# First loads of a decoder layer spread over two issuing queues, and its order of work written anew

## The chip, the cores and the metric

The kernel runs on the 8 cores of one Trainium2 chip. Each core has five engines that run their own instruction streams and meet only at semaphores: TensorE (PE, matrix multiply, with its weight loads shown as PEld), VectorE (DVE), ScalarE (ACT), GpSimd (POOL) and SyncE (SP, which here only issues transfers). Sixteen DMA engines per core move the data. The batch of 32 items is split into 4 items a core, and the cores never talk to each other. The time is the device time of the slowest core in microseconds, the median of the runs shown.

## The reference, cut to what matters

x and the context are (32, 128, 128) in float32: 32 items of 128 tokens of 128 features.

```python
x = x + attn(layernorm(x))          # own layernorm inside, 16 heads of 8, causal window of 32,
                                    # output projection, plus its own residual
x = x + cross(layernorm(x), ctx)    # 16 heads, q = layernorm(x), k = v = ctx
x = x + ffn(layernorm(x))           # gate and up 128 -> 512, relu(g)**2 * u, down 512 -> 128,
                                    # activations rounded to 8 bits a token, weights to -1, 0, 1
```

So each item passes three stages (self attention, cross attention, feed forward), and within each stage scores, a softmax and products follow each other.

## The kernel before

The kernel is written per engine by hand. Each engine has a set of named steps, and one list, `ORDER_TEXT` (L56), gives the order in which all steps stand; `run` (L153) walks it once for every engine and emits the steps that this engine knows. A word is `step.item.part`: `s1.0` and `s1.0.1` are the two halves of item 0's near scores. An engine takes its own steps strictly in this order, so the list decides what stands behind a waiting instruction. Steps of different engines wait for each other by semaphores.

Setup works on two groups, `GROUPS = [(0, 1), (1, B)]` (L51): group 0 is item 0 alone, group 1 is items 1 to 3. For each group the statistics of x (`sstats`, DVE L965 to L974) and a power on POOL (`spow`, L384) give z (`z`, L979), which PE turns (`zT`, L814) and ACT scales out to `xnT` (`xn`, L528), with the layernorm's weights out of `w1`. From `xnT` PE projects keys, queries (`kp`, `qp`, L824) and values (`v`, L836). The first weights `w1` (query, key and value weights, gamma and beta) and x come by the loads at the top of SP's stream. `w2` holds all other weights, `c_kT` and `c_kn` are the context in two layouts.

In the self attention of an item PE writes a mask (`s1m`, L669, out of `strip`, which ACT copies into three more row groups at L521 in step `aconst.0.1`), the near scores (`s1`, L691), then subtracts the maxima that DVE took (`smax`, L992; `sneg`, L702), turns the exponentials (`sT`, L712) and multiplies by the values (`spv`, L725). `wcross` (L844) is a small product for the means of the weights, behind DVE's `wsum` (L937), which waits for `w2`. The cross attention (`c1`, `c2`, `cneg`, `cpv`) and the feed forward (`xqT`, `gate`, `up`, `hT`, `dn`, then `y` on DVE at L1118 and the store) follow. `shift` (L1076) is DVE's step ahead of an item's feed forward products.

`warm` (L799 to L806) is a PE matmul of 512 columns of zeros by zeros into the bank `pv`; no result uses it. There are 17 of them as `warm.0` and 4 as `warm.3`. The first of `warm.0` waits for the zeros, and the `warm.3` wait until ACT has taken the last cross product out of `pv`.

Of the kernel before, what the change touches and what calls it, by code (L numbers as in the profile page):

```python
# [57 lines left out]
fill.0.4 z.0 warm.0.5 sstats.1 warm.0.6 spow.1 warm.0.7 fill.0.3 zT.0 warm.0.8 xn.0 warm.0.9 sbase.0.1 kp.0 aconst.0
v.0 s1m.0 qp.0 km.0 warm.0.10 qc.0 vtake.0 warm.0.11 s1.0 s1.0.1 sbase.0.2 ctx.0 z.1 zT.1 smax.0.1 smax.0 xn.1
warm.0.12 warm.0.13 sneg.0.1 sexp.0.1 fill.0.1 kp.1 sneg.0 kc.1 fill.0.5 sexp.0 km.1 wsum.0 qp.1 sT.0.1 km.2 qc.1  # L60
wcross.0 s1m.1 wmean.0 s1.1 s1.1.1 smax.1 vtake.0.1 stake.0.1 sT.0 v.1 kstack.0 stake.0 vtake.1 sneg.1 smax.1.1
sexp.1 sbase.1 sbase.1.1 spv.0 ctx.0.1 sneg.1.1 spv.0.1 ctx.0.2 vtake.1.1 ctx.0.3 sT.1 s1m.2 s1.2 snorm.0 kstack.0.1
sOn.0 s1.2.1 sexp.1.1 km.3 v.2 fill.0.2 stake.1 sbase.1.2 sT.1.1 vtake.2 smax.2.1 sneg.2.1 warm.0.14 sonT.0 smax.2
sP.0 sneg.2 vtake.2.1 x1.0 v.3 stake.1.1 spv.1 spv.1.1 xstats.0 xpow.0 sexp.2.1 xq.0 sexp.2 snorm.1 xhi.0 s1m.3 s1.3
s1.3.1 sT.2.1 xrest.0 vtake.3 smax.3.1 vtake.3.1 sOn.1 xmid.0 sT.2 xlow.0 sonT.1 sneg.3.1 smax.3 sP.1 x1.1 stake.2.1
qT.0 xstats.1 wround.0 sneg.3 stake.2 spv.2 ctx.0.4 spv.2.1 sexp.3.1 kstack.0.2 snorm.2 xpow.1 sexp.3 xq.1 sT.3.1
qtake.0 stake.3.1 sT.3 c1.0 cmax.0 sOn.2 warm.0.15 stake.3 warm.0.16 cmax.0.1 sonT.2 xhi.1 c2.0 xrest.1 sP.2 cneg.0
qtake.0.1 cneg.0.1 c1.0.1 spv.3 spv.3.1 x1.2 xstats.2 xmid.1 xlow.1 qT.1 cexp.0.1 wround.0.1 c2.0.1 cmax.0.3 xpow.2
cexp.0 cneg.0.3 qtake.1 cmax.0.2 snorm.3 cneg.0.2 c1.1 xq.2 cexp.0.3 cexp.0.2 cmax.1 xhi.2 xrest.2 sOn.3 cpv.0 c2.1
sonT.3 cneg.1 cmax.1.1 sP.3 cneg.1.1 wround.0.2 x1.3 qtake.1.1 xmid.2 xstats.3 cexp.1.1 c1.1.1 xlow.2 cpv.0.1 cexp.1  # L70
ctake.0 cmax.1.3 qT.2 c2.1.1 xpow.3 cOT.0 cneg.1.3 wround.0.3 qtake.2 wround.0.4 cmax.1.2 cnorm.0 cneg.1.2 c1.2
qtake.2.1 xq.3 wround.0.5 cexp.1.3 cpv.1 cexp.1.2 cpv.1.1 c2.2 cmax.2 x2.0 cmax.2.1 c1.2.1 fstats.0 xhi.3 xrest.3
ctake.1 cmax.2.2 cneg.2.1 xmid.3 cneg.2 centre.0 xlow.3 cexp.2.1 cOT.1 qT.3 cmax.2.3 cnorm.1 cexp.2 fpow.0 c2.2.1
fmax.0 x2.1 qtake.3 great.0 fstats.1 cneg.2.2 cneg.2.3 cexp.2.2 cexp.2.3 c1.3 wround.0.6 centre.1 cmax.3.1 fmax.1
fpow.1 cpv.2 qtake.3.1 cpv.2.1 c2.3 ctake.2 cneg.3.1 inv.0 shift.0 xqT.0 cmax.3 cOT.2 c1.3.1 great.1 xqtake.0
cnorm.2 cneg.3 cmax.3.3 cexp.3.1 gate.0 c2.3.1 cexp.3 x2.2 relu.0 cmax.3.2 fprod.0 fstats.2 cneg.3.2 up.0 square.0
cexp.3.2 inv.1 cneg.3.3 cexp.3.3 centre.2 cpv.3 fpow.2 shift.1 gated.0 xqT.1 fmax.2 great.2 cpv.3.1 ctake.3 inv.2
wround.0.7 xqtake.1 cOT.3 hmax.0 gate.1 relu.1 up.1 shift.2 fprod.1 xqT.2 warm.3 warm.3.1 hgreat.0 xqtake.2 cnorm.3
hinv.0 x2.3 gate.2 fstats.3 fpow.3 up.2 square.1 relu.2 square.2 centre.3 hfac.0 fmax.3 gated.1 warm.3.2 great.3
fprod.2 fprod.3 inv.3 shift.3 hshift.0 gated.2 wround.0.8 xqT.3 xqtake.3 hmax.1 gate.3 hmax.2 relu.3 hgreat.1  # L80
warm.3.3 hT.0 hgreat.2 hinv.1 hinv.2 hfac.1 square.3 htake.0 hshift.1 up.3 gated.3 hfac.2 dn.0 hshift.2 hT.1 hT.2
# [1083 lines left out]
```

## Time and profile before

| | us |
|---|---|
| time before, median of 3 runs | 67.58 (67.48 to 67.61) |
| the profiled execution's own time | 67.45 |
| its span on the slowest core (7) | 65.5 |
| spans of all cores | 63.7 to 65.5 |
| PE busy on core 7 | 56.5 (86%) |
| DVE, ACT, POOL busy on core 7 | 46.0, 44.1, 38.2 |

The span is the time from a core's first to its last instruction. The profiled execution took 1.95 us more than the span of its slowest core, which lies around the program. Busy time on PE is modelled (matmuls overlap), so the chain of waits and the timeline tell more than the share.

### The profile page before, as it was taken

How to read it: one execution, taken by the hardware profiler on the slowest of the kernel's cores; microseconds unless marked ns; L12 is line 12 of the kernel's file. 1: busy time of each engine (PE TensorE's matmuls, PEld its weight loads, DVE VectorE, ACT ScalarE, POOL GpSimd, SP SyncE). 2: the span in 40 equal slices, each digit the busy share in tenths (PEclk: the TensorE clock that was granted, in tenths of full speed). 3: DMA queues.
4: the chain of work that ended last, by engine and by line, in shares of the span. 5: the costliest groups of instructions: out<-in, count | busy, mean ns of one | idle time of the engine just before them, and what ended most of it. 6: DMA issues, size and time to landing. Idle time of an engine off the chain costs nothing.

```text
span 65.5 us, 2401 instructions; the slowest of 8 cores (63.7 to 65.5 us)
## 1 busy us (share of the span) xinstructions
PE 56.5 (86%) x955; PEld 34.7 (53%) x955; DVE 46.0 (70%) x145; ACT 44.1 (67%) x94; POOL 38.2 (58%) x87
## 2 busy tenths in 40 slices
...
DMA packets 2314, 3.02 MB, mean 46 GB/s; under 512 B 256, under 2 KB 1920, under 8 KB 2304
## 3 DMA queue, kind: packets, MB, share of 16 engines
...
q8 instruction: 7, 0.11, 0.7%
...
## 4 chain that ended last, share of the span: by engine, by line
PE 70%; DVE 13%; POOL 5%; issue 5%; ACT 2%; DVEq 0%
PE bank_pv L806 10%; PE bank_p L691 8%; PE bank_p L712 6%; PE bank_b L725 4%; DVE c_neg L999 4%; PE bank_p L765 3%; PE bank_c L836 3%; PE bank_a L864 3%; PE bank_p L702 3%; PE bank_p L757 3%; PE bank_a L898 3%; PE bank_pv L786 3%; POOL xc L499 2%; PE bank_b L824 2%; PE bank_p L669 2%
## 5 line engine op out<-in xcount | busy, mean ns | idle before, releaser
L999 DVE TENSOR_REDUCE c_neg<-bank_p 128x4 bf16<-128x512 f32 x16 | 10.4, 684 | 0.7 <-PE bank_p L744 0.7
L806 PE MATMUL bank_pv<-zeros 128*128 128x512 bf16 x21 | 8.4, 511 | 1.2 <-DVE zeros L922 1.2
L593 ACT ACTIVATE c_exp<-bank_p 128x512 f32<-128x512 f32 x16 | 8.8, 596 | 0.5 <-PE bank_p L765 0.2
L992 DVE TENSOR_REDUCE s_neg<-bank_p 128x8 bf16<-128x512 f32 x8 | 5.2, 686 | 3.7 <-PE bank_p L691 3.6
L691 PE MATMUL bank_p<-s_km,s_q 32*32 32x256 f32 x128 | 5.3, 383 | 0.4 <-PE bank_p L691 0.2
L587 ACT COPY s_pT<-bank_p 128x512 f32<-128x512 f32 x8 | 4.5, 590 | 1.6 <-PE bank_p L712 1.4
L765 PE MATMUL bank_p<-ident_b,c_neg 128*128 128x128 bf16 x64 | 5.4, 220 | 0.1
L577 ACT COPY c_q<-bank_a 128x512 bf16<-128x512 bf16 x8 | 4.7, 596 | 1.0 <-PE bank_a L864 0.9
L786 PE MATMUL bank_pv<-c_exp,c_v 128*18 128x128 f32 x128 | 5.1, 275 | 0.3
L712 PE MATMUL bank_p<-ident,s_exp 128*128 128x128 f32 x32 | 4.9, 281 | 0.0
L446 POOL TENSOR_TENSOR c_qrest<-c_qn,c_qslots 128x128 f32<-128x128 f32 x4 | 1.7, 427 | 5.1 <-ACT c_qslots L560 5.1
L582 ACT ACTIVATE s_exp<-bank_p 128x512 f32<-128x512 f32 x8 | 4.6, 607 | 0.1
L765 PEld LDWEIGHTS bank_p<-ident_b,c_neg 128*128 128x128 bf16 x64 | 3.9, 98 | 1.1 <-DVE c_neg L999 0.3
L712 PEld LDWEIGHTS bank_p<-ident,s_exp 128*128 128x128 f32 x32 | 3.5, 141 | 1.3 <-issue 1.0
L806 PEld LDWEIGHTS bank_pv<-zeros 128*128 128x128 bf16 x21 | 2.6, 127 | 3.0 <-issue 1.6
L412 POOL TENSOR_TENSOR s_km<-s_k,head_mask 128x512 f32<-128x512 f32 x3 | 3.1, 1038 | 1.5 <-ACT s_k L542 1.5
L552 ACT COPY s_v<-bank_c 64x192 f32<-64x192 f32 x8 | 2.6, 328 | 1.7 <-PE bank_c L836 1.6
L786 PEld LDWEIGHTS bank_pv<-c_exp,c_v 128*18 128x18 f32 x128 | 2.9, 97 | 1.5 <-issue 0.6
L757 PE MATMUL bank_p<-c_q,c_k 48*128 48x128 bf16 x64 | 3.2, 219 | 0.5 <-ACT c_exp L593 0.5
L691 PEld LDWEIGHTS bank_p<-s_km,s_q 32*32 32x32 f32 x128 | 1.7, 103 | 2.7 <-PE bank_p L691 1.8
L744 PE MATMUL bank_p<-c_k,c_q 48*128 48x128 bf16 x64 | 3.2, 218 | 0.0
L725 PE MATMUL bank_b<-s_v,s_pT 128*32 128x18 f32 x256 | 3.1, 187 | 0.0
...
## 6 DMA issues: line engine op xcount, KB each, us to landing
...
```

The lines of the kernel that those rows point to most:

```text
L577: nc.scalar.copy(c_q[:, g, i * n:(i + 1) * n, :], view[:, i * n:(i + 1) * n, :])\
L582: nc.scalar.activation(s_exp[:, g, i, :], bank[f"p1{i}"][:], ACT.Exp, scale=SCALE)\
L593: nc.scalar.activation(c_exp[:, g % 2, i, :], bank[name][:], ACT.Exp, scale=SCALE)\
L691: last = mm(columns[block_(b)], s_q[group(r), g * S + b * WINDOW:g * S + (b + 1) * WINDOW], s_km[group(r), g, :, first_key(b):first_key(b) ...
L712: last = tr(bank[f"p2{i}"][:, at], s_exp[:, g, i, at], ident[:])
L725: last = mm(bank["b"][block_(b), pair * VC:pair * VC + PAIR], s_pT[:, g, i, first:first + WINDOW], s_v[:, g, first_key(b) // WINDOW, pair, :],
L757: mm(bank[f"p2{odd}"][:, j * S:(j + 1) * S], c_k[half(h), h // 2, g * S:(g + 1) * S], c_q[half(h), g, h // 2, :], start=(j == 0), stop=Fal ...
L765: last = mm(bank[name][:, j * S:(j + 1) * S], c_neg[:, g, n:n + 1].to_broadcast([128, S]), ident_b[:], start=False, stop=True, skip_group_ ...
L786: last = mm(bank["pv"][VC * j:VC * j + PAIR, two * S:(two + 1) * S], c_v[:, g].rearrange("p h c -> p (h c)")[:, first:first + PAIR], cross ...
L806: mm(bank["pv"][:], zeros[:, 0:128], zeros[:], start=True, stop=True, skip_group_check=True)
L992: V.tensor_reduce(s_neg[:, g, i * 2 * HPC:(i + 1) * 2 * HPC], bank[name][:].rearrange("p (j k) -> p j k", k=NEAR), AX.X, ALU.max, negate=T ...
L999: V.tensor_reduce(c_neg[:, g, i * HPC:(i + 1) * HPC], bank[name][:].rearrange("p (j k) -> p j k", j=HPC), AX.X, ALU.max, negate=True).then ...
```

## The change

The load of `w1` leaves SP's stream and becomes the first instruction of ACT's. On SP the load of the other items' x follows the load of item 0's x at once. Then SP waits until item 0's x has landed, and only then issues `c_kT`, `w2` and `c_kn`. The list of the order is written anew; it has 19 `warm.0` in place of 17, 13 `warm.3` in place of 4, and nothing else is added or removed.

```diff
             sp.dma_start(x_in[:, 0:GROUPS[0][1], :], x[:, 0:GROUPS[0][1], :]).then_inc(x_first, 16)
-            sp.dma_start(w1[:], w_first).then_inc(w1_in, 16)
             sp.dma_start(x_in[:, GROUPS[0][1]:B, :], x[:, GROUPS[0][1]:B, :]).then_inc(x_others, 16)
+            sp.wait_ge(x_first, 16)
             sp.dma_start(c_kT[:], ctx_t).then_inc(kT_in, 16)
...
         def _(act):
 
+            nc.scalar.dma_start(w1[:], w_first).then_inc(w1_in, 16)
             act.wait_ge(consts_set, 1)
...
-warm.0 const.0 const.0.1 const.0.2 warm.0.1 sstats.0 spow.0 warm.0.2 sbase.0 hmask.0 aconst.0.1 warm.0.3 warm.0.4
+sstats.0 fill.0.4 warm.0 const.0 warm.0.1 warm.0.2 warm.0.3 const.0.1 warm.0.4 const.0.2 spow.0 z.0 warm.0.5
```

PE at the start of the program, before: item 0's z is turned, then two `warm`, the key projection, the values (L836), the mask (L669), the query projection, two `warm`, all 32 score matmuls of item 0 (L691), and only then the z of the other items (L814 x3).

```order
L806 MATMUL bank_pv<-zeros 128x512 x8
L814 MATMUL bank_a<-ident,z 128x128
L806 MATMUL bank_pv<-zeros 128x512 x2
L824 MATMUL bank_b<-xnT,w 128x128
L836 MATMUL bank_c<-w,xnT 64x64 x6
L669 MATMUL bank_p<-strip,ident_b 32x512 x8
L824 MATMUL bank_a<-xnT,w 128x128
L806 MATMUL bank_pv<-zeros 128x512 x2
L691 MATMUL bank_p<-s_km,s_q 32x256 x16
L814 MATMUL bank_a<-ident,z 128x128 x3
L806 MATMUL bank_pv<-zeros 128x512 x2
L702 MATMUL bank_p<-s_neg,ident_b 128x512
```

The same place now (lines are two further down).

```order
L808 MATMUL bank_pv<-zeros 128x512 x8
L816 MATMUL bank_a<-ident,z 128x128
L808 MATMUL bank_pv<-zeros 128x512
L826 MATMUL bank_b<-xnT,w 128x128
L826 MATMUL bank_a<-xnT,w 128x128
L838 MATMUL bank_c<-w,xnT 64x64 x6
L671 MATMUL bank_p<-strip,ident_b 32x512 x8
L693 MATMUL bank_p<-s_km,s_q 32x256 x8
L816 MATMUL bank_a<-ident,z 128x128 x3
L693 MATMUL bank_p<-s_km,s_q 32x256 x8
L808 MATMUL bank_pv<-zeros 128x512
L826 MATMUL bank_b<-xnT,w 128x384
```

The turn of the others' z moved from behind item 0's scores to between their halves, three `warm` left this stretch, and the others' key projection stands ahead of the first `sneg`. Further on, before item 1's scores, the values of item 1 (L836) now come first and `wcross` (L844) comes after item 1's scores.

ACT at the start of the program, before.

```order
L511 ACT_TABLE_LOAD
L511 ACTIVATE table_scrap<-minus_half 128x1
L521 COPY strip<-strip 32x256 x3
L528 ACTIVATE xnT<-bank_a,w 128x128
L517 CAST ident_b<-ident 128x128
L535 COPY s_q<-bank_a 128x128
L552 COPY s_v<-bank_c 64x24x8
```

ACT at the same place now.

```order
L511 DMA w<-in_w_first 128x386
L513 ACT_TABLE_LOAD
L513 ACTIVATE table_scrap<-minus_half 128x1
L530 ACTIVATE xnT<-bank_a,w 128x128
L519 CAST ident_b<-ident 128x128
L523 COPY strip<-strip 32x256 x3
L537 COPY s_q<-bank_a 128x128
L554 COPY s_v<-bank_c 64x24x8
```

The load stands first, and the three copies of the mask's strip moved from ahead of `xnT` to behind it, between it and the copy of the queries.

PE in the feed forward of the last items, before, from the turn of item 2's rounded activations (L871) on.

```order
L871 MATMUL bank_a<-ident,xr 128x128
L806 MATMUL bank_pv<-zeros 128x512 x2
L879 MATMUL bank_a<-wq,xqT 128x512
L887 MATMUL bank_c<-wq,xqT 128x512
L806 MATMUL bank_pv<-zeros 128x512
L871 MATMUL bank_a<-ident,xr 128x128
L879 MATMUL bank_p<-wq,xqT 128x512
L806 MATMUL bank_pv<-zeros 128x512
L898 MATMUL bank_a<-ident,hidden 128x128 x4
L887 MATMUL bank_p<-wq,xqT 128x512
L907 MATMUL bank_c<-wq,hT 128x128 x4
L898 MATMUL bank_a<-ident,hidden 128x128 x4
```

The same place now.

```order
L873 MATMUL bank_a<-ident,xr 128x128
L808 MATMUL bank_pv<-zeros 128x512 x2
L881 MATMUL bank_a<-wq,xqT 128x512
L808 MATMUL bank_pv<-zeros 128x512 x3
L889 MATMUL bank_c<-wq,xqT 128x512
L808 MATMUL bank_pv<-zeros 128x512
L873 MATMUL bank_a<-ident,xr 128x128
L881 MATMUL bank_p<-wq,xqT 128x512
L889 MATMUL bank_p<-wq,xqT 128x512
L900 MATMUL bank_a<-ident,hidden 128x128 x4
L808 MATMUL bank_pv<-zeros 128x512
L909 MATMUL bank_c<-wq,hT 128x128 x4
```

Three `warm` now stand between item 2's gate and up products where none stood, one moved from behind item 3's gate product to behind the first turn of the hidden values, and six more follow further down, among the remaining turns and down products.

## Rows read from the trace of the kernel before

**Rows 1.** Spans and clocks: core, its span, its mean granted TensorE clock.

```profile
core 5: 63.8 us, clock 0.999
core 6: 64.3 us, clock 0.961
core 7: 65.5 us, clock 0.944
```

**Rows 2.** Chain of waits, core 7, in order of time: start us, us, what.

```profile
11.24 0.88 PE bank_b L824 x2
...
12.34 0.65 PE bank_a L824 x2
12.98 0.44 PE bank_p L712 x4
...
13.88 0.68 PE bank_p L691 x16
...
15.85 0.50 PE bank_c L836 x12
...
21.33 0.22 PE bank_pv L806
...
37.81 0.27 DVE c_rs L1008
```

**Rows 3.** Timeline, core 7: start us, us, engine, line, instruction, [idle before <-releaser].

```profile
0.79 0.38 SPq L328 DMA_DIRECT2D x_in<-in_x  x1
...
1.24 0.41 SPq L329 DMA_DIRECT2D w<-in_w_first  x1
...
1.70 0.42 SPq L330 DMA_DIRECT2D x_in<-in_x  x1
...
2.77 0.29 DVE L965 BATCH_NORM_STATS2 s_bn<-x_in 128x6 f32<-128x128 f32 x1 [0.52 <-DMA x_in<-in_x]
...
3.06 1.26 ACT L521 COPY strip<-strip 32x256 bf16<-32x256 bf16 x3 [0.77 <-POOL strip L343]
...
5.26 0.46 ACT L528 ACTIVATE xnT<-bank_a,w 128x128 f32<-128x128 f32 x1 [0.94 <-PE bank_a L814]
5.62 0.29 ACT L517 CAST ident_b<-ident 128x128 bf16<-128x128 f32 x1
5.63 0.68 DVE L965 BATCH_NORM_STATS2 s_bn<-x_in 128x6 f32<-128x128 f32 x3 [1.07 <-DMA x_in<-in_x]
...
7.19 0.41 PE L669 MATMUL bank_p<-strip,ident_b 32*32 32x512 bf16 x8
...
7.77 0.86 DVE L979 TENSOR_SCALAR z<-x_in,s_mv,s_rstd 128x128 f32<-128x128 f32 x3 [0.38 <-POOL s_rstd L384]
...
8.46 1.44 PE L691 MATMUL bank_p<-s_km,s_q 32*32 32x256 f32 x32
...
9.84 0.55 PE L814 MATMUL bank_a<-ident,z 128*128 128x128 f32 x3
...
10.03 1.29 DVE L992 TENSOR_REDUCE s_neg<-bank_p 128x8 bf16<-128x512 f32 x2 [1.41 <-PE bank_p L691]
...
10.42 0.67 ACT L528 ACTIVATE xnT<-bank_a,w 128x384 f32<-128x384 f32 x1 [1.89 <-PE bank_a L814]
```

**Rows 4.** Timeline of DVE, core 7: last `shift` and last `y`.

```profile
54.21 0.29 DVE L1076 TENSOR_SCALAR xr<-xc,f_small 128x128 f32<-128x128 f32 x1
...
63.14 0.35 DVE L1118 SCALAR_TENSOR_TENSOR y_out<-bank_p,h_small,x 128x128 f32<-128x128 f32 x1 [0.59 <-PE bank_p L907]
```

**Rows 5.** The same two of core 5.

```profile
53.66 0.29 DVE L1076 TENSOR_SCALAR xr<-xc,f_small 128x128 f32<-128x128 f32 x1
...
61.42 0.35 DVE L1118 SCALAR_TENSOR_TENSOR y_out<-bank_p,h_small,x 128x128 f32<-128x128 f32 x1 [0.49 <-PE bank_p L907]
```

**Rows 6.** Windows of PE, core 7: stretch, us, PE busy, granted clock, DMA share, GB/s.

```profile
56.00:58.00 2.00, 1.76 (x7) 0.50 0.00 0
```

**Rows 7.** Waits of core 2: engine and line, waited for, us, times, longest.

```profile
ACT xnT L528 <- DMA w<-in_w_first: 1.1, 1, 1.1
```

More of the change, by code:

```diff
@@ L56 @@
 ORDER_TEXT = """
-warm.0 const.0 const.0.1 const.0.2 warm.0.1 sstats.0 spow.0 warm.0.2 sbase.0 hmask.0 aconst.0.1 warm.0.3 warm.0.4
[L58 to L81, printed above, removed]
@@ L82 @@
-htake.1 hmax.3 dn.1 y.0 store.0 hgreat.3 hinv.3 hfac.3 htake.2 hshift.3 y.1 store.1 hT.3 htake.3 dn.2 y.2 dn.3 y.3
-store.2 store.3
+sstats.0 fill.0.4 warm.0 const.0 warm.0.1 warm.0.2 warm.0.3 const.0.1 warm.0.4 const.0.2 spow.0 z.0 warm.0.5
+warm.0.6 warm.0.7 zT.0 sstats.1 hmask.0 fill.0.3 xn.0 warm.0.8 fill.0.5 kp.0 km.0 spow.1 ctx.0 qp.0 v.0 aconst.0
+aconst.0.1 qc.0 s1m.0 z.1 ctx.0.1 s1.0 vtake.0 zT.1 s1.0.1 xn.1 vtake.0.1 warm.0.9 smax.0 kp.1 sneg.0 smax.0.1 qp.1
+kc.1 sexp.0 kstack.0 km.1 sneg.0.1 v.1 sbase.0 wsum.0 sT.0 sexp.0.1 sbase.0.1 qc.1 vtake.1 s1m.1 s1.1 ctx.0.2 km.2
@@ new lines @@
+s1.1.1 smax.1 km.3 fill.0.2 vtake.1.1 ctx.0.3 sT.0.1 stake.0 sbase.1 wcross.0 warm.0.10 sneg.1 smax.1.1 stake.0.1
+v.2 sbase.0.2 sneg.1.1 wmean.0 wround.0 warm.0.11 spv.0 spv.0.1 wround.0.1 sexp.1 s1m.2 s1.2 vtake.2 sexp.1.1 s1.2.1
+snorm.0 smax.2 sOn.0 sonT.0 sT.1 vtake.2.1 sT.1.1 stake.1 sneg.2 smax.2.1 sexp.2 sP.0 sneg.2.1 x1.0 warm.0.12
+xstats.0 sexp.2.1 fill.0.1 warm.0.13 spv.1 stake.1.1 s1m.3 xpow.0 s1.3 sbase.1.1 xq.0 xhi.0 spv.1.1 xrest.0 xmid.0
+snorm.1 s1.3.1 kstack.0.1 xlow.0 sT.2 sbase.1.2 sOn.1 smax.3 warm.0.14 sonT.1 sT.2.1 stake.2 sneg.3 smax.3.1 sP.1
```

19 lines of the change are left out of this document (added).

## Prediction, made before the changed kernel had run

> **What bounds the kernel now.** I read the spans first: they reach from 63.8 on core 5 to 65.5 us on core 7, and the long ones go with a low mean clock [rows 1]. So two things set the time, the program itself and how long TensorE keeps its full clock on the worst core. Then I read the chain of waits, and the timeline of the slowest core at its start and its end. From item 1's scores at 13.88 up to 37.81, where DVE first enters it, the chain is PE but for hundredths of a microsecond: projections, turns, scores and values follow each other [rows 2]. There the moment at which PE becomes continuous decides, and it hangs on the start: the statistics of item 0 start at 2.77, its `xnT` at 5.26, its scores at 8.46, its first maxima at 10.03, and the others' `xnT` only at 10.42, after ACT sat 1.89 us idle for the turn at 9.84 [rows 3]. That turn was not late because its z was late: z of the others was done at 7.77 + 0.86 = 8.63. The 32 score matmuls of item 0 (1.44 us) stood in front of it on PE. This is the one clear waste of the start.
>
> In the last third DVE and POOL steps set the pace, PE is sparse, and the clock falls. From the last `shift` to the last `y` core 7 needs 63.14 - 54.21 = 8.93 us, core 5 needs 61.42 - 53.66 = 7.76 us [rows 4, 5]. The instructions are the same, 1.17 us apart: core 5 had a mean clock of 0.999, core 7 ran at 0.50 between 56 and 58, which is 1.2 GHz in place of 2.4 [rows 1, 6]. Up to the last `shift` the two are only 0.55 us apart.
>
> **The loads.** SP's first three issues stand 0.46 us apart (0.79, 1.24, 1.70) [rows 3]. Taking `w1` out moves the issue of the others' x from 1.70 to 1.24. `xnT`, which needs `w1`, was released by PE's turn at 5.26, not by the load, so an earlier `w1` is worth nothing on core 7; on a core like 2, where the load did end that wait [rows 7], it is worth a few tenths. The others' x was in at 5.63, 3.93 us after its issue. Now it has 0.46 us less of SP ahead and the three large loads no longer on its heels. I take 5.0, between 5.17 (only the issue moves) and 3.2 (as quick as item 0's x, 1.98 us from issue to statistics). The later loads start when item 0's x is in, near 2.8 in place of 2.16, so up to 0.6 us later. What waits for the largest of them is `wsum` on DVE; it is followed by item 1's maxima, not needed before 14.4, and PE's `wcross` no longer stands ahead of item 1's scores. I cost these 0.6 us at nothing; the cover is gone when `w2` lands after 12.6, and from there each us costs one.
>
> First the row: the step from one SP issue to the next is 0.46 us, and that is what the second queue saves the others' x [rows 3]. The Trainium skill's page DMA: Bandwidth & Descriptors (section Issuing engines are not separate DMA queues) says that loads started by different engines run on the same 16 DMA engines and interleave, and that a second issuer saves only issue time. By this rule the landing would be 5.17, by my value 5.0, and the sum the same, since either is in time (below).
>
> What the move does to item 0's own x is not in the trace: `w1` now starts at the same moment, not 0.46 us later. Lower bound 0. Upper bound: item 0's x lands as late after its issue as `w1` did at most, 5.26 - 1.24 = 4.0 us, so at 4.8 in place of 2.77, 2.0 us later. I take 0.2, near the low end, since a head start of 0.46 us is all that it loses.
>
> **The start, step by step** (core 7, without that 0.2). `xnT` at 5.26, the identity's copy at 5.62 for 0.29, so until 5.91. Here the new order costs something: the three strip copies (1.26 us) lay in ACT's idle time at 3.06 and now stand behind `xnT`, until 7.17. PE's mask (0.41) waits for them: until 7.6; the query copy fits beside it. Item 0's first scores start at 7.6 against 8.46, which four `warm` and the old place of the query projection had pushed back. Half of the scores 0.72: 8.3. The others' turn needs z, which before was done 8.63 - 5.63 = 3.0 us after the landing, so now at 8.0 and in time; any landing up to 5.3 is. Turn 0.55: 8.9. Second half 0.72: 9.6. Maxima start at 9.7 against 10.03. The others' `xnT` (0.67) runs beside the second half, 9.0 to 9.7, against 10.42. Then on PE: `warm` 0.22, keys 0.88, `sneg` 0.22 (512 columns like a `warm`), queries 0.65, `sneg` 0.22, values of item 1 0.50, first turn 0.44, mask 0.41 [rows 2, 3]. Sum 3.54: item 1's scores start at 13.1 against 13.88, 0.8 earlier, and the values of item 1 are done, which stood at 15.85 for 0.50. That is a lead of 1.3 in PE work, less a little for `wcross`, which now comes later: 1.2. Ends: 0.3 (only the maxima's gain survives) and 1.5 (lead of the others' `xnT`, 10.42 - 9.0).
>
> **The middle.** The same matmuls in another order, and nine `warm` between here and the cross attention where three stood: six more at 0.22 are 1.3 us of PE [rows 2]. The pieces of the chain from 13.88 to 37.81, each at the shortest duration that its kind has there, add to 21.6 of 23.9 us, so some 2 us of short waits hide in PE's modelled ends. Fillers that lie in them cost 0, fillers that don't cost 1.3 in all. I take 0.1, because the new list puts most of them right before or behind a `sneg`, a turn of `s_o` or an output product, steps whose input comes from DVE or ACT.
>
> **The tail.** Nine more `warm` at 0.22 are 2.0 us of PE, but in core 7's last 9 us PE waits ahead of most of its products. Right ahead of an awaited product each can cost up to 0.22; I take 0.1 in all, between 0 and 2.0. Their return is the clock. Ahead of core 7's fall stood the sparse stretch from item 2's gate product to item 3's; three fillers more stand in it now. I expect that fall to go: 1.17 us [rows 4, 5]. A late fall, as core 6 had it (64.3 us with a clock of 0.961 against 63.8 [rows 1]), may stay, since only a single filler stands there between two groups of products. It costs 0.5, and one of eight cores is enough to have it, so I count 1.17 - 0.5 = 0.67.
>
> **Sum**, against the profiled execution's 67.45: - 1.2 start, + 0.2 item 0's x, + 0.1 fillers in the middle, + 0.1 in the tail, - 0.67 clock = 65.98. That execution stands 0.13 below the median of 67.58, so the forecast as a median is 66.1, a gain of 2.2%. The rivals' times below are medians too.
>
> **Rivals.**
> *The clock stays full everywhere* (0.17): the late fall goes too, 66.1 - 0.5 = 65.6. For it: 13 fillers in place of 4. Against: few of them where core 6 fell.
> *The clock falls as before* (0.17): the start gains, the tail doesn't: 66.1 + 0.67 = 66.8. For it: the stretch ahead of the first `warm.3` has no filler now either.
> *The lead melts in the middle* (0.13): DVE and ACT (46.0 and 44.1 us busy) set the pace there and not PE, so that only 0.3 of 1.2 is left: 66.1 + 0.9 = 67.0, with fillers that cost, up to 67.9. For it: an order made anew can put a step behind a wait that this trace doesn't show. Against: the chain of before has only PE there [rows 2].
> *The change doesn't do what it says* (0.06): the others' x lands at 5.63 as before. Then z is done at 8.63 and the turn starts at 8.7 in place of 8.3, with the second half of item 0's scores behind it: 66.1 + 0.4 = 66.5.
> *Slower than before: item 0's x shares with `w1`* (0.10). Place: the DMA engines from 0.8 us on. Price: one for one, since statistics, z, turn, `xnT`, mask and scores hang on this landing, and now all later loads too. It decides from 1.7 us of delay on (67.58 - 66.1 + 0.2), a landing at 4.4; at the bound of 2.0 the time is 66.1 - 0.2 + 2.0 = 67.9. Against: SP's queue had `w1` 0.46 us behind and still served item 0's x in 1.98 us. The Trainium skill's page DMA: Bandwidth & Descriptors (section Queues, rings and completion order) says that each DMA engine goes round-robin between the queues that have work, a packet at a time, so that item 0's x would no longer be served ahead of `w1`. No row here has two queues at work on loads.
>
> **How the numbers follow.** The forecast has 0.37. From 65.6, less 0.5 for a lead at its upper end and no delay of item 0's x, to 67.0 with 0.4 for fillers that cost, only the slower rival and the far ends are left out: range 65.1 to 67.4. About 0.2% (0.13 us) is what a measurement of this kernel can tell from no change. Faster: forecast, full clock, clock as before, no earlier landing, and most of the melting lead, together 0.84; same 0.05 and slower 0.11 from the sharing rival and the melting one's upper end.
>
> **What would show each step.** The others' turn between the halves of item 0's scores, near 8.3 to 8.6; first `xnT` near 5.3 to 5.5, released by PE; the strip copies right behind it until 7.2 to 7.4; item 1's scores at 13.1 to 13.3; `wsum` not waiting past 12.6. The last `shift` of the slowest core near 53.4, and from there 8.4 us to the last `y`, 7.9 where the clock holds. First statistics after 4.0 would prove the sharing rival; a lead of 1 us at item 1 that is gone at item 3, the melting one. A stretch below full clock before 50 us would be a case that I have not priced and would make the prediction wrong.

## The result and the profile after: slower by 5.9%

| | before | after |
|---|---|---|
| median of 4 runs each, us | 67.53 (66.72 to 67.61) | 71.31 (71.24 to 71.45) |
| the profiled execution's own time | 67.45 | 71.31 |
| spans of the cores | 63.7 to 65.5 | 67.8 to 69.6 |

The ratio is 1.059, interval 1.051 to 1.067. The forecast was 66.1 with a range of 65.1 to 67.4, and the sign was wrong. Some executions of any kernel fall in a slower state of the chip: the ratios below compare executions of the faster state alone, the medians are of all runs, and where a ratio is missing there were too few fast ones for an interval.

The spans and clocks after, the view of [rows 1]: core, its span, its mean granted clock.

```profile
core 0: 69.6 us, clock 1.000
...
core 3: 69.1 us, clock 0.995
core 4: 67.8 us, clock 0.950
...
core 6: 67.9 us, clock 0.950
```

No core is left at 64. And this time a low clock goes with the shortest spans, which is the first thing to explain.

Timeline of core 0, the slowest, the view of [rows 3]: start us, us, engine, line, instruction, [idle before <-releaser].

```profile
0.79 0.40 ACTq L511 DMA_DIRECT2D w<-in_w_first  x1
...
1.24 3.59 PE L808 MATMUL bank_pv<-zeros 128*128 128x512 bf16 x8 [1.24 <-DVE zeros L924]
1.24 0.41 SPq L330 DMA_DIRECT2D x_in<-in_x  x1
...
3.58 0.29 DVE L967 BATCH_NORM_STATS2 s_bn<-x_in 128x6 f32<-128x128 f32 x1 [1.34 <-DMA x_in<-in_x]
...
5.03 1.19 DVE L981 TENSOR_SCALAR z<-x_in,s_mv,s_rstd 128x128 f32<-128x128 f32 x1 [0.69 <-POOL s_rstd L385]
5.08 1.06 POOL L379 MEMSET s_v<- 128x1152 f32 x1
5.29 0.93 DVE L967 BATCH_NORM_STATS2 s_bn<-x_in 128x6 f32<-128x128 f32 x3
...
6.36 0.45 PE L816 MATMUL bank_a<-ident,z 128*128 128x128 f32 x1 [1.53 <-DVE z L981]
6.61 0.63 PE L808 MATMUL bank_pv<-zeros 128*128 128x512 bf16 x1
...
6.92 0.46 ACT L530 ACTIVATE xnT<-bank_a,w 128x128 f32<-128x128 f32 x1 [4.20 <-PE bank_a L816]
...
7.58 1.26 ACT L523 COPY strip<-strip 32x256 bf16<-32x256 bf16 x3
...
8.48 1.16 POOL L422 TENSOR_TENSOR c_krest<-c_kT,c_kparts 128x512 f32<-128x512 f32 x1
...
8.94 1.29 DVE L981 TENSOR_SCALAR z<-x_in,s_mv,s_rstd 128x128 f32<-128x128 f32 x3
...
9.82 1.08 PE L693 MATMUL bank_p<-s_km,s_q 32*32 32x256 f32 x16
10.82 0.90 PE L816 MATMUL bank_a<-ident,z 128*128 128x128 f32 x3
...
12.80 1.29 DVE L994 TENSOR_REDUCE s_neg<-bank_p 128x8 bf16<-128x512 f32 x2 [2.57 <-PE bank_p L693]
```

Three things stand in it. The statistics of item 0 start 0.81 us later than in [rows 3] (3.58 for 2.77). Its z, recorded from 5.03, ends at 6.22, 0.08 us behind the end of POOL's memset (5.08 + 1.06 = 6.14), where before it took 0.35 us; z of the others ends 0.43 us later than its 0.86 us of [rows 3] would make it. And TensorE is slow: a filler (a `warm` matmul, 512 columns) takes 0.63 us, the turn of the others' z 0.90 for 0.55, and sixteen of item 0's score matmuls take 1.08, where the prediction counted 0.72.

The statistics of the others at 5.29 show no wait for a load: they stand right behind item 0's z in VectorE's order. Their x was in well before, 3.0 us after its issue at 1.24, so at 4.2 (DMA issues of core 0: queue, size, us from issue to landing):

```profile
x_in<-in_x SPq DMA_DIRECT2D x1, 192.0 KB, 3.0
x_in<-in_x SPq DMA_DIRECT2D x1, 64.0 KB, 2.8
```

PE's slowness is the lower level, 1.2 GHz in place of 2.4. Core 0 prints a granted clock of 1.00 throughout, but on core 4 the same durations stand beside a recorded 0.50. Windows of core 4: stretch, length, busy time of PE, PEld, DVE, ACT and POOL, granted clock, DMA share, GB/s.

```profile
8.00:9.00 1.00, 0.65 (x20) 0.44 (x18) 1.00 (x2) 0.95 (x4) 0.92 (x2) 0.81 1.05 270
9.00:10.00 1.00, 1.00 (x24) 0.34 (x16) 1.00 (x3) 0.14 (x1) 0.58 (x1) 0.50 0.66 202
...
15.00:16.00 1.00, 1.00 (x9) 0.25 (x9) 0.22 (x1) 0.19 (x2) 1.00 (x2) 0.78 0.00 0
16.00:17.00 1.00, 1.00 (x24) 0.76 (x22) 0.00 (x0) 1.00 (x3) 0.91 (x4) 1.00 0.00 0
```

The fillers of the same core, inside that stretch and behind it (timeline of PE):

```profile
12.16 0.61 PE L808 MATMUL bank_pv<-zeros 128*128 128x512 bf16 x1
...
19.11 0.38 PE L808 MATMUL bank_pv<-zeros 128*128 128x512 bf16 x1
```

So 0.38 us is a filler at the full level and 0.61 to 0.63 one at the lower. Read by that measure, all eight cores start low, before and after. Before, all eight were full by 7.3 us. After, cores 4 and 6 became full near 6 us, fell back at about 8.6 and 8.2 (worked out from the clock of the window 8:9) and rose again between 15 and 15.5; the other six did not rise until 16 to 17 us. The mean of 0.950 on cores 4 and 6 is this fall; the six that were worse off print 1.000 or 0.995, as if nothing were recorded until a first change.

Chain of waits of core 0, beside [rows 2]: start us, us, what.

```profile
13.09 1.49 PE bank_b L826 x2
...
18.14 0.54 PE bank_p L693 x16
```

The others' key projection takes 1.49 us for 0.88, and item 1's scores start at 18.14, which was 13.88. Last `shift` and last `y` of core 0, beside [rows 4, 5]:

```profile
59.45 0.29 DVE L1078 TENSOR_SCALAR xr<-xc,f_small 128x128 f32<-128x128 f32 x1
...
67.21 0.35 DVE L1120 SCALAR_TENSOR_TENSOR y_out<-bank_p,h_small,x 128x128 f32<-128x128 f32 x1 [0.37 <-PE bank_p L909]
```

7.76 us, what core 5 had before at its full clock: the tail's clock holds, on this core and on the other seven (7.75 to 7.77). The whole loss lies before item 1's maxima, and one subtraction shows it. From the start of item 1's maxima to the end of the span it is 63.8 - 14.71 = 49.1 us on core 5 before, and 68.2 - 19.04 = 49.2 on core 1 after. Core 0 has 50.2; 0.79 of the difference is one pause of PE in the middle of 64 products, at a place where core 1 has none, which nothing in the profile releases (core 1 of the kernel before has one of 0.82 us near 13 us, so such pauses are not the new order's own):

```profile
37.86 0.25 PE L727 MATMUL bank_b<-s_v,s_pT 128*32 128x18 f32 x5 [0.79 <-issue]
```

### The profile page after: what moved, and what is told of

Its sections match the earlier page's. It is cut to its first block, busy times and chain, and to the rows that moved or that the text cites. A ratio compares the mean times of both kernels' runs of the same rounds, so it can differ in the third digit from the quotient of the medians.

```text
span 69.6 us, 2415 instructions; the slowest of 8 cores (67.8 to 69.6 us)
## 1 busy us (share of the span) xinstructions
PE 57.8 (83%) x958; PEld 35.5 (51%) x966; DVE 46.3 (67%) x145; ACT 44.0 (63%) x94; POOL 38.2 (55%) x87
## 2 busy tenths in 40 slices
DMA packets 2315, 3.04 MB, mean 44 GB/s; under 512 B 256, under 2 KB 1920, under 8 KB 2304
## 4 chain that ended last, share of the span: by engine, by line
PE 51%; DVE 18%; POOL 15%; issue 6%; DMA 4%; ACT 1%; POOLq 1%; DVEq 0%; ACTq 0%
PE bank_p L693 8%; PE bank_p L714 5%; DVE c_neg L1001 5%; PE bank_b L727 4%; DMA x_in<-in_x 4%; PE bank_p L704 3%; PE bank_c L838 3%; PE bank_pv L808 3%; PE bank_b L826 3%; PE bank_a L826 2%; POOL f_rstd L472 2%; PE bank_p L671 2%; POOL xc L500 2%; PE bank_p L746 2%; PE bank_a L816 2%
## 5 line engine op out<-in xcount | busy, mean ns | idle before, releaser
L808 PE MATMUL bank_pv<-zeros 128*128 128x512 bf16 x26 | 9.9, 465 | 1.3 <-DVE zeros L924 1.2
L693 PE MATMUL bank_p<-s_km,s_q 32*32 32x256 f32 x128 | 6.1, 442 | 0.3 <-PE bank_p L693 0.3
L808 PEld LDWEIGHTS bank_pv<-zeros 128*128 128x128 bf16 x32 | 3.5, 114 | 4.2 <-issue 2.5
L530 ACT ACTIVATE xnT<-bank_a,w 128x128 f32<-128x128 f32 (+1 forms) x2 | 1.1, 564 | 6.1 <-PE bank_a L816 6.1
L443 POOL TENSOR_TENSOR c_rstd<-c_var,minus_half 128x1 f32<-128x1 f32 x4 | 2.2, 548 | 3.9 <-DVE c_var L961 3.9
L452 POOL TENSOR_TENSOR c_qslots<-c_qrest,c_qslots 128x128 bf16<-128x128 f32 x4 | 1.7, 426 | 4.5 <-ACT c_qslots L562 4.5
L727 PEld LDWEIGHTS bank_b<-s_v,s_pT 128*32 128x32 f32 x256 | 2.8, 111 | 2.3 <-issue 1.3
L704 PE MATMUL bank_p<-s_neg,ident_b 128*128 128x512 bf16 x8 | 3.6, 445 | 0.1
```

The source lines that it names most:

```text
L693: last = mm(columns[block_(b)], s_q[group(r), g * S + b * WINDOW:g * S + (b + 1) * WINDOW], s_km[group(r), g, :, first_key(b):first_key(b) ...
L704: mm(bank[f"p1{i}"][:], ident_b[:], s_neg[:, g, i * 2 * HPC:(i + 1) * 2 * HPC].unsqueeze(2).to_broadcast([128, 2 * HPC, NEAR]), start=Fals ...
L727: last = mm(bank["b"][block_(b), pair * VC:pair * VC + PAIR], s_pT[:, g, i, first:first + WINDOW], s_v[:, g, first_key(b) // WINDOW, pair, :],
L808: mm(bank["pv"][:], zeros[:, 0:128], zeros[:], start=True, stop=True, skip_group_check=True)
```

## The experiments

Theory: TensorE idles ahead of its first turn, stays at its lower level or falls back to it, and does everything up to item 1's scores at nearly half speed. What makes it idle is item 0's x (late, because a second queue is at work) and z (held up by POOL). Rivals: the lateness itself is the loss, and the level only goes with it; the new order is slower in itself; the loss lies in the tail or the middle.

| label | what it is | median us | ratio (interval) | item 1's maxima start | spans, profiled run |
|---|---|---|---|---|---|
| | before | 67.53 | 1 | 14.69 to 15.45 | 63.7 to 65.5 |
| | after | 71.31 | 1.059 (1.051 to 1.067) | 18.41 to 19.74 | 67.8 to 69.6 |
| e1 | new order, old loads | 70.54 | 1.047 (1.043 to 1.051) | 15.23 to 18.92 | 64.7 to 68.3 |
| e2 | old order, new loads | 70.98 | 1.052 (1.045 to 1.059) | 15.27 to 15.76, and 19.50 to 19.77 | 64.2 to 65.0, and 68.5 to 68.8 |
| e7 | before, w1 on ACT | 71.44 | 1.059 (1.049 to 1.070) | 15.26 to 16.29, and 19.23 to 20.17 | 64.7 to 66.3, and 68.8 to 69.2 |
| e8 | new sequence, one queue | 67.79 | 1.003 (0.997 to 1.008) | 14.89 to 15.77 | 63.9 to 65.6 |
| e13 | before, memset beside z | 70.83 | 1.053 (1.047 to 1.058) | 15.21 to 15.57, and 20.00 | 64.3 to 65.3, and 69.0 |
| e3 | after, memset later | 71.35 | 1.052 (1.045 to 1.059) | 17.84 to 19.77 | 67.4 to 70.3 |
| e5 | before, three fillers fewer | 70.75 | 1.048 (1.037 to 1.058) | 18.06 to 19.22 | 67.8 to 68.9 |
| e4 | after, seven early fillers more | 68.69 | | 16.17 to 17.64 | 65.6 to 66.8 |
| e12 | e4's kind, POOL mended | 67.90 | 1.007 (1.001 to 1.013) | 15.42 to 16.51 | 64.7 to 66.7 |
| e10 | new order, old loads, POOL mended | 70.06 | | 14.61 to 15.27, and 18.05 | 63.8 to 64.6, and 68.4 |
| e15 | e10 with its sparse stretch filled | 67.80 | 0.999 (0.993 to 1.004) | 14.57 to 16.75 | 64.0 to 66.1 |
| e11 | before, others' turn between the halves | 67.73 | 0.997 (0.990 to 1.003) | 14.99 to 16.02 | 64.0 to 65.0 |
| e6 | before, nine tail fillers more | 66.77 | 0.986 (0.981 to 0.992) | 14.67 to 15.35 | 63.6 to 64.3 |

### Loads or order: each alone does it

e1 is the kernel before with the new `ORDER_TEXT`, e2 the changed kernel with the old one. Here and below, lines of `ORDER_TEXT` are cut to the words around the change, and `...` stands for lines left out.

```diff
# e1, on before
-warm.0 const.0 const.0.1 const.0.2 warm.0.1 sstats.0 spow.0 warm.0.2 sbase.0 hmask.0 aconst.0.1 warm.0.3 warm.0.4
...
+sstats.0 fill.0.4 warm.0 const.0 warm.0.1 warm.0.2 warm.0.3 const.0.1 warm.0.4 const.0.2 spow.0 z.0 warm.0.5
...
# e2, on before
-            sp.dma_start(w1[:], w_first).then_inc(w1_in, 16)
...
+            sp.wait_ge(x_first, 16)
...
+            nc.scalar.dma_start(w1[:], w_first).then_inc(w1_in, 16)
```

> The new order with the loads as before (w1 on SP between the two loads of x, no wait). The result of the change was 71.31 against 67.53 us. Theory A (the loads are to blame: item 0's x 0.8 us late, PE then idle between 4.8 and 6.4 us, and TensorE at its lower level up to 16.6 us): first statistics back at 2.8, PE without a long gap before the key projection, score matmuls of item 0 at full rate, and about 66.1 us as first forecast (65.5 to 66.8). Theory B (the new order is to blame, above all POOL's long memset of s_v beside DVE's z of item 0, which made z 1.19 us in place of 0.35): z of item 0 still takes over 1 us, PE still idles, the clock still stays low, and 69.5 to 71 us. Theory C (both in part): 67.5 to 69.

> The order of before with the new loads (w1 from ScalarE's queue, the others' x second on SP, later loads behind a wait for item 0's x). Theory A (loads to blame): first statistics near 3.6 in place of 2.8, two warm matmuls fewer under cover, clock late, 69 to 71 us. Theory B (order to blame): the 0.8 us go one for one into the time and nothing else, 68.2 to 68.5 us, less if the others' x is what was waited for.

Either half alone costs 3 us and more (3.05 and 3.49 by the medians), and together they cost 3.8, little more than one: the two causes meet in one effect. e2 shows it best, since the cores of its profiled run fall in two groups with nothing between, 64.2 to 65.0 and 68.5 to 68.8 us. The first turn and the fillers behind it on core 0 (span 64.5), timeline of PE:

```profile
5.37 0.43 PE L815 MATMUL bank_a<-ident,z 128*128 128x128 f32 x1 [0.53 <-DVE z L980]
5.61 0.62 PE L807 MATMUL bank_pv<-zeros 128*128 128x512 bf16 x2
```

And on core 4 (span 68.7):

```profile
5.38 0.45 PE L815 MATMUL bank_a<-ident,z 128*128 128x128 f32 x1 [0.54 <-DVE z L980]
5.62 1.06 PE L807 MATMUL bank_pv<-zeros 128*128 128x512 bf16 x2
```

To 0.01 us the same work at the same time, and one core rose while the other stayed low until about 17 us. It is a lottery, and the time of eight cores is the loser's. The kernel before plays it too, with better odds: in 5 of the 52 runs of it that were taken beside the experiments, one core has a span of 68.6 to 69.4 and the time is 70.6 to 71.4. In e7 and e13 below it is all four runs each. e2 also shows the price of a loss, 68.7 - 64.5 = 4.2 us on a core, with the lateness taken out.

### The loads: it is the second queue

```diff
# e7
-            sp.dma_start(w1[:], w_first).then_inc(w1_in, 16)
...
+            nc.scalar.dma_start(w1[:], w_first).then_inc(w1_in, 16)
# e8
-            sp.dma_start(w1[:], w_first).then_inc(w1_in, 16)
             sp.dma_start(x_in[:, GROUPS[0][1]:B, :], x[:, GROUPS[0][1]:B, :]).then_inc(x_others, 16)
+            sp.dma_start(w1[:], w_first).then_inc(w1_in, 16)
+            sp.wait_ge(x_first, 16)
```

> The kernel before with w1 issued from ScalarE and the others' x second on SP, but without SP's wait ahead of the later loads. If a second queue at work slows item 0's x, its first statistics start at 3.3 to 4.0 as in the changed kernel (2.7 before) and the time is 70 to 71. If SP's wait had a part in the delay, they start near 2.8 and the time is 67.0 to 67.5.

> The kernel before with all loads on SP in the sequence item 0's x, the others' x, w1, then the wait for item 0's x, then the rest. If the second queue slows item 0's x, its first statistics start at 2.7 here, w1 lands at 5.2 to 5.7 and ends the wait of the first xnT on some cores, time 67.3 to 68.0. If it is the others' x that takes from it, the statistics start at 3.3 to 4.0 and the time is 70 to 71.

Core 2 of e7, then core 2 of e8, first statistics (and in e8 those of the others):

```profile
3.48 0.29 DVE L965 BATCH_NORM_STATS2 s_bn<-x_in 128x6 f32<-128x128 f32 x1 [1.23 <-DMA x_in<-in_x]
```

```profile
2.74 0.29 DVE L966 BATCH_NORM_STATS2 s_bn<-x_in 128x6 f32<-128x128 f32 x1 [0.50 <-DMA x_in<-in_x]
...
4.44 0.67 DVE L966 BATCH_NORM_STATS2 s_bn<-x_in 128x6 f32<-128x128 f32 x3
```

Over the eight cores item 0's x is in at 3.38 to 4.37 with `w1` on the second queue and at 2.65 to 3.05 on one. Over all profiled runs it is never in before 3.28 with two queues (48 cores) and at 2.61 to 3.13 on 68 of 72 cores with one; the other four have 3.46 to 3.95, for a reason that no row shows. The wait on SP has no part in it: e7 has none, e8 has it. So what delays item 0's x is `w1` beside it, not the others' x behind it. The Trainium skill's page DMA: Bandwidth & Descriptors (section Queues, rings and completion order) has the DMA engines take turns between the queues with work; the trace agrees, with a landing 2.8 us after the issue for 2.0. e8 also has the gain that the change was after, without its price: the others' x is in by 4.4 at the latest, 1.2 us earlier than in [rows 3]. With the old order it buys no time (67.79).

### z beside POOL

e13 moves POOL's memsets in the kernel before to where the new order has them; e3 moves the large one in the changed kernel from ahead of `kp.0` to ahead of `kc.1`.

```diff
# e13
-sstats.0 spow.0 warm.0.2
+sstats.0 fill.0.4 spow.0 fill.0.5 warm.0.2
...
-warm.0.4 fill.0.4 z.0
+warm.0.4 z.0
...
-kc.1 fill.0.5 sexp.0
+kc.1 sexp.0
# e3
-warm.0.8 fill.0.5 kp.0
+warm.0.8 kp.0
...
-kc.1 sexp.0 kstack.0
+fill.0.5 kc.1 sexp.0 kstack.0
```

> The kernel before with its loads, where POOL sets the large part of s_v to zero (1.06 us) right behind the power for item 0's z, as the new order does, and nothing else changed. Theory (z waits for POOL's memset, PE idles, the level stays low): z of item 0 takes 1.2 us in place of 0.35, its turn comes at 5.4 to 5.5 in place of 4.7, at least one core stays at its lower level until 13 to 16 us with a span near 68, time 70 to 71. Rival (z's 0.85 is paid once and no more): all spans 64.5 to 66, time 68.2 to 68.6.

> The changed kernel with one word of its order moved: POOL's 1.06 us memset of s_v for items 1 to 3 stands behind the others' query projection in the order in place of beside z of item 0. If the memset slows z by sharing a way into SBUF, z of item 0 is back at 0.35 us, everything after it 0.85 us earlier, and PE's gap shrinks from 1.5 to 0.7 us: 70.4 us if only that is gained, 67.5 to 69 us if the shorter gap also brings the full clock back before the scores. If z is slow for another reason, z stays at 1.2 us and the time at 71.3.

e13, core 0, timeline:

```profile
4.06 1.06 POOL L378 MEMSET s_v<- 128x1152 f32 x1
4.15 1.05 DVE L979 TENSOR_SCALAR z<-x_in,s_mv,s_rstd 128x128 f32<-128x128 f32 x1 [0.60 <-POOL s_rstd L384]
```

z again ends right behind the memset, 0.7 us late. Seven cores of this run rose all the same and have spans of 64.3 to 65.3. On core 3, whose x came late by itself (3.46) and whose z was so 0.75 us later still, PE idled 1.61 us, the level fell back at 7.4 us, and the span is 69.0. So this core lost by the memset and a late x together; but in each of e13's four runs at least one core has 68.7 and more, and none in the seven runs of before beside it. The median of 70.83 is the theory's number. In e3 z of item 0 is back at 0.35 us, and the time doesn't move, where 70.4 or less was expected, because the memset only found the next z. Core 7 of e3:

```profile
7.57 3.04 DVE L981 TENSOR_SCALAR z<-x_in,s_mv,s_rstd 128x128 f32<-128x128 f32 x3
...
9.48 1.05 POOL L379 MEMSET s_v<- 128x1152 f32 x1
```

Three z in 3.04 us for 0.86: they wait first for L422 and then for the memset. PE idled 1.89 us for them, and all six cores that had risen fell back (spans of all eight 67.4 to 70.3). The Trainium skill's page SBUF — State Buffer (section Who interferes with whom) says that a VectorE instruction in a two-port mode, which `tensor_scalar` can enter, contends with GpSimd for a shared pair of ports, and that whoever issues first gets it for the whole instruction while the other fully blocks. The ends in e13 agree; in which mode z runs no row shows. In the changed kernel z is recorded 0.05 us ahead of the memset and still ends after it, so there the recorded start doesn't tell who held the lock.

### The level: fewer fillers, more fillers

e5 is the kernel before without three of the eight `warm.0` ahead of the first turn. e4 is the changed kernel with three more ahead of the first turn, one ahead of the first key projection and three ahead of the others' turn.

```diff
# e5
-const.0.2 warm.0.1 sstats.0 spow.0 warm.0.2 sbase.0 hmask.0 aconst.0.1 warm.0.3 warm.0.4
+const.0.2 sstats.0 spow.0 sbase.0 hmask.0 aconst.0.1 warm.0.4
# e4
-warm.0.6 warm.0.7 zT.0
+warm.0.6 warm.0.7 warm.0.19 warm.0.20 warm.0.21 zT.0
...
-warm.0.8 fill.0.5 kp.0
+warm.0.8 warm.0.22 fill.0.5 kp.0
...
-vtake.0 zT.1
+vtake.0 warm.0.23 warm.0.24 warm.0.25 zT.1
```

> The kernel before with its loads and its order, but three fewer fillers ahead of the turn of item 0's z (five in place of eight). Theory (idle ahead of the first turn costs the full level): on at least one core the level stays low until 13 to 16 us, its span is near 68, the time 69.5 to 71; first statistics stay at 2.7. Rival (the loads and the collisions cost the time): nothing hangs on these fillers, 67.5 as before.

> The changed kernel with seven more fillers early: three ahead of the turn of item 0's z (where PE idles 1.2 to 1.7 us), one ahead of the first key projection, three ahead of the turn of the others' z. Theory (TensorE stays at its lower level because it idles ahead of the first turn): most cores run 128x512 fillers in 0.38 rather than 0.63 us from about 7 us on and keep that, item 1's maxima start near 16.5 on them in place of 18.4 to 19.7, time 68 to 69. Rival (the loss is the late load and the collisions of z with POOL, the level only follows): the level stays low until 14 to 16 us as before, and seven fillers at 0.43 each add to it: 72 to 73.

e5 is the plainest proof: loads, z and the rest of the order are those of the kernel before, with first statistics at 2.62 to 2.92 and the first turn at 4.6 to 4.9. Only three matmuls of zeros are gone, and all eight cores have spans of 67.8 to 68.9. Core 0 of e5:

```profile
4.71 0.45 PE L814 MATMUL bank_a<-ident,z 128*128 128x128 f32 x1 [1.15 <-DVE z L979]
4.95 1.06 PE L806 MATMUL bank_pv<-zeros 128*128 128x512 bf16 x2
```

e4 goes the other way: with x as late and z as slow as in the changed kernel, seven of eight cores are full behind the first turn, and the time falls by 2.6 us to 68.69. Core 0 of e4:

```profile
6.25 0.30 PE L816 MATMUL bank_a<-ident,z 128*128 128x128 f32 x1
6.39 0.60 PE L808 MATMUL bank_pv<-zeros 128*128 128x512 bf16 x2
```

The rival that the lateness is the loss had 72 to 73 for e4 and 67.5 for e5, and is out.

### What is left of the new order

e10 is the new order on the old loads, with `fill.0.5` and `ctx.0.1` (L422) moved behind `xn.1`, POOL's `sbase` steps moved forward and one filler more; e15 adds three fillers between the mask and the others' turn and puts the strip copies back ahead of z. e12 does e10's mending on e4, with one filler less ahead of the first turn. e11 is e6 (below) with the others' turn between the halves and their key projection ahead of the first `sneg`.

```diff
# e10, on e1
-fill.0.3 xn.0 warm.0.8 fill.0.5 kp.0 km.0 spow.1 ctx.0 qp.0
+fill.0.3 sbase.0 xn.0 warm.0.8 warm.0.19 kp.0 km.0 spow.1 sbase.0.1 sbase.0.2 ctx.0 qp.0
...
-z.1 ctx.0.1 s1.0 vtake.0 zT.1 s1.0.1 xn.1 vtake.0.1
+z.1 s1.0 vtake.0 zT.1 s1.0.1 xn.1 vtake.0.1 fill.0.5 ctx.0.1
...
# e15, on e10
-warm.0.4 const.0.2 spow.0
+warm.0.4 const.0.2 aconst.0.1 spow.0
...
-aconst.0.1 qc.0 s1m.0 z.1 s1.0 vtake.0 zT.1
+qc.0 s1m.0 z.1 warm.0.20 s1.0 vtake.0 warm.0.21 warm.0.22 zT.1
# e11, on e6
-s1.0 s1.0.1 sbase.0.2 ctx.0 z.1 zT.1 smax.0.1 smax.0 xn.1 warm.0.12 warm.0.13 sneg.0.1 sexp.0.1 fill.0.1 kp.1
+s1.0 sbase.0.2 ctx.0 z.1 zT.1 s1.0.1 xn.1 smax.0.1 smax.0 warm.0.12 kp.1 warm.0.13 sneg.0.1 sexp.0.1 fill.0.1
```

> The new order on the old loads, with POOL's work in the early part in the old sequence (the memset and the subtraction for the context behind both z) and one more early filler. Theory (the new order lost by its two collisions of z with POOL and by the level they cost, and is good for about a microsecond in the middle, which the cross attention gives back): first turn at 4.7, item 0's maxima at 9.4, item 1's at 14.3 to 14.5, spans 63.3 to 64.3 with a full level to the end, time 66.2 to 66.8. Rival (the new order is slower in itself): spans of 64.7 and more on cores at full level, time 67.5 and more.

> The mended new order on the old loads with the strip copies back in ScalarE's early idle time and three more fillers between the mask and the others' turn, where TensorE was 0.44 busy from 7 to 8 us ahead of the fall on core 2. Theory (that sparse stretch is what let the level fall there): no core falls back between 8 and 16 us, spans 63.6 to 64.6, time 66.2 to 67.0, the same as the old order with tail fillers within 0.3%. Rival (the fall comes at random, whatever stands there): one core in eight still at 68, time 69 to 70.

> The changed kernel with its own loads, POOL's early work in the old sequence and six more early fillers (two ahead of the first turn, one ahead of the first key projection, three ahead of the others' turn). Theory (the loss of the changed kernel is the level, two collisions of z with POOL and 0.8 us of item 0's x): against the run with seven fillers alone, whose item 1's maxima came at 16.3 and whose spans were 65.7, the collisions go, 0.4 to 0.9 us: maxima of item 1 at 15.4 to 15.9, spans 64.8 to 65.3 at full level, time 67.0 to 67.9. Rival (something else in the new order still costs 3 us): spans stay at 65.7 and more.

> The kernel before with the nine tail fillers and the others' turn moved between the halves of item 0's scores, their key projection ahead of the first subtraction of maxima; old loads. By the term of the prediction for this step (others' xnT 0.7 earlier, item 1's scores earlier) item 1's maxima come 0.4 to 0.8 us earlier than with the tail fillers alone (14.7 to 15.35), spans 63.1 to 63.9, time 66.1 to 66.5. Rival (item 0's later second half takes it back): 66.7 to 67.2.

e10: the first turn is back at 4.6 to 5.1 and all cores rise, but core 2 falls back, span 68.4, and makes the time of 70.06, where the theory had 66.2 to 66.8. The rival's sign is missing all the same: it had 64.7 and more on cores at full level, and the other seven have 63.8 to 64.6. The windows of core 2, columns as above:

```profile
7.00:8.00 1.00, 0.44 (x13) 0.18 (x15) 0.88 (x4) 0.61 (x3) 0.82 (x1) 1.00 0.80 280
8.00:9.00 1.00, 0.63 (x16) 0.15 (x16) 0.88 (x3) 0.00 (x0) 0.90 (x4) 1.00 1.00 321
9.00:10.00 1.00, 0.90 (x11) 0.59 (x19) 0.00 (x0) 0.00 (x0) 1.00 (x3) 0.51 0.60 219
```

Ahead of the fall PE waited for the strip copies (0.35 us), the masked keys (0.28) and z of the others (0.48). e15 shortens and fills that stretch, both at once, and no core falls back before 16 us. Its time of 67.80 is above the 66.2 to 67.0 that I expected, for reasons on single cores: core 3's x came late (3.68), core 6 has the pause among the products of L726, core 4 lost the clock in the tail (its row for 58 to 60 us has 0.59). e12 ends 0.8 us below e4 by the medians, at the upper edge of what I expected; item 1's maxima are 0.1 to 1.6 us earlier on seven of eight cores (15.42 to 16.51, where I had 15.4 to 15.9), and five of its eight spans are 65.3 or less, where the rival had 65.7 and more.

On cores at full level the order is worth nothing. Core 7 of e10 has item 1's maxima at 14.61, item 3's at 23.46, the last `shift` at 53.69 and the last `y` at 61.45; core 5 before has 14.71, 24.27, 53.66 and 61.42. The lead of 0.8 us at item 3 is gone at the last `shift`: item 3's normalised query comes at 38.30 for 37.77. The early turn is worth nothing either. On core 4 of e11 the others' x is in at 5.92, and on core 2 before at 5.94: their `xnT` comes at 9.63 for 10.12, so the turn itself gains the half microsecond that was meant, but item 1's maxima come at 15.43 for 15.00. Item 1's scores of core 4 in e11, then of core 2 before:

```profile
13.94 0.18 PEld L691 LDWEIGHTS bank_p<-s_km,s_q 32*32 32x32 f32 x16 [0.19 <-POOL s_km L412]
```

```profile
13.51 0.18 PEld L691 LDWEIGHTS bank_p<-s_km,s_q 32*32 32x32 f32 x16 [0.24 <-POOL s_km L412]
```

Both wait for POOL's masking of item 1's keys, which hangs on ACT's copy of them (12.29 in e11, 11.85 before). In e11 PE has the keys ready earlier (by 11.32), but in ACT's order the copy stands behind item 0's first exponential, and this starts at 11.79 for 10.90, since item 0's second half of scores stands behind the others' turn and the first `sneg` behind their keys. That is the rival's mechanism: the later second half takes the gain back. By the ratios (0.997 for e6's 0.986) most of the tail's gain is gone as well. Two of e11's four runs have 67.0 and 67.1, in the rival's 66.7 to 67.2, and two, with cores that lost their clock late (0.974), 68.3 and 68.5. So the theory's 66.1 to 66.5 is out, and how much more than its rival e11 loses is not shown.

### The tail: a version that beats both

e6 is the kernel before with nine more `warm.3`: three behind `gate.2`, one ahead of and one behind `dn.0`, one each behind `hT.2` and `hT.3`, two behind `dn.2`.

```diff
-gate.2 fstats.3
+gate.2 warm.3.4 warm.3.5 warm.3.6 fstats.3
...
-hfac.2 dn.0 hshift.2 hT.1 hT.2
+hfac.2 warm.3.7 dn.0 warm.3.8 hshift.2 hT.1 hT.2 warm.3.9
...
-hT.3 htake.3 dn.2 y.2
+hT.3 warm.3.10 htake.3 dn.2 warm.3.11 warm.3.12 y.2
```

> The kernel before with nine more fillers in the feed forward of the last items at the places that the new order gives them (13 warm.3 in place of 4), all else as it was. If fillers keep the clock there, the slowest core needs 7.8 to 8.0 us from the last shift to the last y in place of 8.93, and the time falls by 0.5 to 1.2 us, to 66.4 to 67.0. If the fall has another cause, nothing changes (67.4 to 67.7) or the fillers cost up to 0.3.

66.77 us, ratio 0.986. Core 7, where [rows 6] had 0.50 for the same stretch:

```profile
56.00:58.00 2.00, 1.21 (x11) 0.55 (x8) 1.86 (x9) 1.97 (x5) 0.09 (x1) 1.00 0.00 0
```

All eight cores have a clock of 1.000, and from the last `shift` to the last `y` it is 7.77 us on core 7 (54.10 to 61.87) for 8.93. In one of ten runs a core still lost the start (span 68.6, 70.62 us), so the lottery is not closed by it. Nor do such fillers always hold the tail: e15 has all thirteen of the new order, and its core 4 needs 9.22 us from the last `shift` to the last `y`.

## Why the prediction was wrong, point by point

- **Item 0's x** (0.2 us for `w1` beside it): mis-sized by four times. It is 0.81 us on core 0, and 3.28 to 3.72 for 2.66 to 2.81 over the cores. Both ends of the bound, 0 and 2.0, held. e7 and e8 show the cause that the sharing rival named.
- **Its price, "one for one", decided from 1.7 us on**: this is the step that failed worst. 0.81 us of delay, with 0.84 of z beside the memset, made PE idle for 1.53 us, and with that the level was lost until 16 to 17 us. What the level costs by itself is 4.2 us on a core (e2), five times the delay. The price is a step, not a slope, and I had drawn the rival's point of decision from a slope.
- **The memset of POOL**: not in the sum at all. The list moves `fill.0.5` and `ctx.0.1` forward, into both z, and I costed only what moved on PE and ACT. 0.84 and 0.43 us of direct delay, and e13 shows that the first alone can lose the level.
- **The early fillers**: I counted four `warm` as what "had pushed back" item 0's scores, and gave their loss no price. With the stretch thinned the level fell back there (core 2 of e10), and with it filled it did not (e15). e5 shows the same of the fillers ahead of the first turn: three of those eight are worth 3 us.
- **A lead of 1.2 us at item 1's scores**: failed. The turn does stand between the halves and the strip copies do stand behind `xnT`, but with all delays mended (e10) the lead at item 1's maxima is 0.1 us. The sum ran along PE alone, as the chain of core 7 did; on core 2 (above) the scores already waited for POOL's `s_km`, and through it for ACT's copy of the keys.
- **Others' x at 5.0**: it was in at 4.2 on core 0, well ahead of that, and nothing came of it: its statistics stood behind item 0's late z, and its own z was then held up by POOL. That is 1 us before the 5.17 that the earlier issue alone would give, so the load itself was quicker too (3.0 us for 3.9). **`w1` worth nothing on the chain**: right, the first `xnT` is still released by the turn. **The later loads at nothing**: right, `wsum` on core 0 starts at 14.01, right behind item 0's maxima, and on no core does a load other than item 0's x end a wait of a computing engine.
- **The middle, 0.1 us for the fillers**: right in size (39.08 us from item 1's maxima to the last `shift` in e10, 38.95 before), and inside it the melting rival's mechanism: 0.7 us won from item 1's maxima to item 3's, 0.8 lost behind them. (That rival's upper end of 67.9 is not what the prediction's own 1.3 us for all fillers gives, which is 68.2; nothing hung on it.)
- **The tail, -0.67 and +0.1**: right in kind, too small for this part alone. e6 measures it alone: 66.77 against 67.49, a gain of 0.7 by the medians and 0.9 by the ratio.
- The text did name the failure ("a stretch below full clock before 50 us would be a case that I have not priced"), and gave it no chance. Rows of before could have priced it: core 7's tail in [rows 4 to 6] shows what a sparse stretch does.

The sum as measured, in medians: 71.31 - 67.53 = 3.8 us, of which early fillers and POOL's old sequence together give back 3.4 (e12), and 0.4 is left for the late x less the tail's gain. By the medians 2.6 of the 3.4 are the fillers' (e4), but e4's four runs reach from 67.74 to 69.15, so how the two share it is rough. Medians of before differ by up to 0.35 us between these comparisons, so the last term is rough too.

**Still open:** why one core rises and another doesn't with the same work at the same time; why item 0's x comes late on single cores with one queue; and the pause of 0.8 us on PE, which appears on some cores of some kernels, the kernel before among them.
